# Cross-attention scores of a decoder layer: each head's product on its own 32 rows of the array

## The diff under test

Both kinds of score products now contract the 32 rows of their own head alone. A slot no longer serves one head, but two: for the row maxima one query tile of two heads, for the exponentials half of the keys of two heads; matmuls of the two heads alternate and write different banks. The zeros in `kx` are still written, and the number of matmuls and of their columns is as before.

```diff
+        def head_of(s, e):
+            return 2 * (s // 2) + e
+        def exp_bank(j, e):
+            return bank[2 + 2 * e + j]
...
-                    pair = 2 + 2 * (n % 2)
-                    for j in range(2):
-                        act.activation(pt[:, n % (2 * GH), 512 * j:512 * j + 512], bank[pair + j][:, :], ACT.Exp)\
+                    j = g % 2
+                    for e in range(2):
+                        slot = (GH * i + head_of(g, e)) % (2 * GH)
+                        act.activation(pt[:, slot, 512 * j:512 * j + 512], exp_bank(j, e)[:, :], ACT.Exp)\
                             .then_inc(exp_done, 1)
...
-            def scores(i, g):
+            def scores(i, s):
                 b, a = i // NG, i % NG
-                for q in range(QT):
-                    n = 2 * (GH * i + g) + q
+                for e in range(2):
+                    n = 2 * (GH * i + s) + e
+                    g, q = head_of(s, e), s % 2
+                    rows = slice(32 * g, 32 * g + 32)
                     behind = 4 if n < 2 * GH else 2
                     if n >= behind:
                         pe.wait_ge(max_done, n - behind + 1)
-                    pe.matmul(score_bank(n)[:, :], qx_t[:, a, (2 * b + q) * P:(2 * b + q + 1) * P],
-                              kx[:, a, g, b * SK:(b + 1) * SK], start=True, stop=True).then_inc(s_ready, 1)
+                    pe.matmul(score_bank(n)[:, :], qx_t[rows, a, (2 * b + q) * P:(2 * b + q + 1) * P],
+                              kx[rows, a, g, b * SK:(b + 1) * SK], start=True, stop=True).then_inc(s_ready, 1)
...
-                pair = 2 + 2 * (n % 2)
-                for j in range(2):
-                    pe.matmul(bank[pair + j][:, :], ident_b[:, :],
+                for e in range(2):
+                    pe.matmul(exp_bank(j, e)[:, :], ident_b[:, :],
                               mbias_t[:, 2 * j:2 * j + 2, :].rearrange("p k q -> p (k q)"),
                               start=True, stop=False, skip_group_check=True)
-                    for k in range(2):
-                        at = b * SK + (2 * j + k) * P
-                        mm = pe.matmul(bank[pair + j][:, k * S:(k + 1) * S], kx[:, a, g, at:at + P],
-                                       qm_t[:, i % 2, :], start=False, stop=(k == 1), skip_group_check=True)
+                for k in range(2):
+                    at = b * SK + (2 * j + k) * P
+                    for e in range(2):
+                        g = head_of(s, e)
+                        rows = slice(32 * g, 32 * g + 32)
+                        mm = pe.matmul(exp_bank(j, e)[:, k * S:(k + 1) * S], kx[rows, a, g, at:at + P],
+                                       qm_t[rows, i % 2, :], start=False, stop=(k == 1), skip_group_check=True)
```

More of the change, by code:

```diff
@@ L679, in turn_negmax, with scores_t @@
                 mm.then_inc(turn_full, 1)
-            def scores_t(i, g):
+            def scores_t(i, s):
                 b, a = i // NG, i % NG
-                n = GH * i + g
+                n, j = GH * i + s, s % 2
                 pe.wait_ge(turn_free, full(f"qm{i}"))
@@ L1005, in _, with row_max @@
             context_values(0)
-            def row_max(i, g):
+            def row_max(i, s):
                 b, a = i // NG, i % NG
-                for q in range(QT):
-                    n = 2 * (GH * i + g) + q
+                for e in range(2):
+                    n = 2 * (GH * i + s) + e
                     dve.wait_ge(s_ready, n + 1)
@@ L1012, in row_max @@
                         dve.wait_ge(max_done, n - 3)
-                    h = GH * a + g
+                    h, q = GH * a + head_of(s, e), s % 2
                     dve.tensor_tensor_reduce(junk[:, n % 4, :], score_bank(n)[:, :], mbias[:, q, :], 1.0, LOWEST,
```

## The computation

```python
query, key_h, value = split(q @ wq.T + bq), split(k @ wk.T + bk), split(v @ wv.T + bv)
scores = einsum('bhqd,bhkd->bhqk', query, key_h) / sqrt(8)
scores = where(mask == 0, -1e9, scores)
x = einsum('bhqk,bhkd->bhqd', softmax(scores), value)
x = layernorm(x_in + x @ wo.T + bo)
```

## The kernel as it stood

| | before |
|---|---|
| time, median of 3 runs (lowest to highest) | 190.14 us (188.53 to 190.48) |
| span of the profiled execution | 185.6 us |
| TensorE matmul, busy | 158.0 us (85%) |
| TensorE weight load, busy | 124.0 us (67%) |
| VectorE, busy | 141.8 us (76%) |
| ScalarE, busy | 105.7 us (57%) |
| GpSimd, busy | 77.1 us (42%) |
| chain that ended last | PE 53%, DMA 14%, VectorE 12%, issue 9% |
| granted clock of TensorE, 45 to 150 us | 1.00 of full speed in each stretch |

### Profiler output for the unedited kernel

How to read it: one execution, slowest core, us unless ns; L and a number is a source line. 1 busy time by engine, 2 the same in 40 slices (tenths; PEclk the granted TensorE clock), 3 DMA queues, 4 the chain that set the end, 5 groups by cost and what they waited for, 6 DMA issues and landing times.

```text
span 185.6 us, 3591 instructions
## 1 busy us (share of the span) xinstructions
PE 158.0 (85%) x1166; PEld 124.0 (67%) x1166; DVE 141.8 (76%) x417; ACT 105.7 (57%) x227; POOL 77.1 (42%) x80
## 2 busy tenths in 40 slices
PE   6992793299789999998989989999898699999960
PEld 5471782187556675665656567798697599999940
DVE  4598997097887676687876934597899999889873
ACT  6850032003636473658586858999567388868810
POOL 8839310000121200018282829166765365645521
PEclk9999589759999999999999999999999999999996
DMA  4756499996000000000000000070000052010000
GB/s 146 266 193 238 132 202 165 252 428 298 0 0 4 0 0 5 2 0 4 0 0 0 4 2 0 5 225 1 2 5 0 3 167 63 0 32 2 2 0 28
DMA packets 4108, 13.33 MB, mean 72 GB/s; under 512 B 449, under 2 KB 1242, under 8 KB 3834
## 3 DMA queue, kind: packets, MB, share of 16 engines
q1 hardware_dynamic: 4090, 13.11, 23.0%
HBM read 11.13 MB, written 1.85 MB: 70 GB/s over the span
## 4 chain that ended last, share of the span: by engine, by line
PE 53%; DMA 14%; DVE 12%; issue 9%; POOL 5%; ACT 3%; SPq 2%; POOLq 0%; DVEq 0%; ACTq 0%
PE bank L770 11%; PE bank L788 10%; PE bank L670 8%; DMA kx<-heads 7%; PE bank L690 6%; PE bank L695 6%; PE bank L711 5%; DMA region_m<-mask 5%; DVE region_j L1014 2%; PE bank L678 2%; POOL region_n L349 2%; POOL qx L401 1%; PE bank L553 1%; DMA heads<-region_p 1%; DVE qx L1028 1%
## 5 line engine op out<-in xcount | busy, mean ns | idle before, releaser
L485 ACT ACTIVATE region_p<-bank 128x512 f32<-128x512 f32 x64 | 35.0, 606 | 39.7 <-PE bank L695 39.6
L1014 DVE CUSTOM_DVE_ANT_0 region_j<-bank,mbias 128x512 bf16<-128x512 f32 x64 | 41.4, 687 | 15.7 <-PE bank L670 15.3
L788 PE MATMUL bank<-qx,kx 128*128 128x256 f32 x192 | 34.2, 286 | 1.1 <-POOL qx L401 0.8
L695 PE MATMUL bank<-qm_t,kx 128*128 128x256 f32 x128 | 33.7, 374 | 0.0
L770 PE MATMUL bank<-qx_t,kx 128*128 128x256 f32 x192 | 33.7, 288 | 0.0
L670 PE MATMUL bank<-kx,qx_t 128*128 128x512 f32 x64 | 25.8, 471 | 5.7 <-DMA kx<-heads 5.6
L788 PEld LDWEIGHTS bank<-qx,kx 128*128 128x128 f32 x192 | 27.8, 191 | 1.8 <-POOL qx L401 1.2
L770 PEld LDWEIGHTS bank<-qx_t,kx 128*128 128x128 f32 x192 | 27.2, 191 | 0.7 <-ACT region_p L517 0.3
L695 PEld LDWEIGHTS bank<-qm_t,kx 128*128 128x128 f32 x128 | 25.0, 196 | 1.6
L690 PE MATMUL bank<-mbias_t,ident_b 128*128 128x512 bf16 x64 | 24.9, 390 | 0.1
L374 POOL TENSOR_TENSOR kx<-w1s,kx 128x512 fp32r<-128x512 f32 x8 | 10.5, 1307 | 32.5 <-ACT kx L440 32.5
(11 more groups left out here) (147 smaller groups left out, 270.8 us busy)
## 6 DMA issues: line engine op xcount, KB each, us to landing
w1s<-w SPq DMA_DIRECT2D x1, 2304.0 KB, 18.2
w2s<-w SPq DMA_DIRECT2D x1, 2304.0 KB, 23.3
region_p<-weights SPq DMA_DIRECT2D x8, 256.0 KB, 3.7
heads<-region_p SPq DMA_DIRECT2D x3, 512.0 KB, 4.2
kx<-heads SPq DMA_DIRECT2D x4, 384.0 KB
region_p<-ctx_w SPq DMA_DIRECT2D x1, 640.0 KB, 6.4
region_m<-mask SPq DMA_DIRECT2D x1, 512.0 KB, 9.3
region_x<-x_t_w SPq DMA_DIRECT2D x1, 320.0 KB, 3.2
```

The costliest lines, as they stand in the source:

```text
L485: act.activation(pt[:, n % (2 * GH), 512 * j:512 * j + 512], bank[pair + j][:, :], ACT.Exp)\
L695: mm = pe.matmul(bank[pair + j][:, k * S:(k + 1) * S], kx[:, a, g, at:at + P], qm_t[:, i % 2, :], start=False, stop=(k == 1), skip_group_c ...
L788: mm = pe.matmul(bank[4 + n % 3][:, 0:S], lhs[2 * o + 1][:, w], rhs[:, u % 4, :], start=(hc == 0 and k == 0), stop=(hc == HC - 1 and k == 2))
L1014: dve.tensor_tensor_reduce(junk[:, n % 4, :], score_bank(n)[:, :], mbias[:, q, :], 1.0, LOWEST, ALU.add, ALU.max, rowmax[:, 2 * b + q, h:h ...
```

## Forecast, written ahead of the run

TensorE was taken to set the pace in the cross-attention steps, with VectorE limiting the gain: 0.8 x 7 = 5.6 us less, a little given back at the FFN start, 190.1 - 5 = 185 us, range 179 to 191.5.

## Measured

Slower: a run takes 5.0% more time than it did.

| | before | after |
|---|---|---|
| time, median of 4 runs (lowest to highest) | 189.53 us (188.53 to 190.48) | 197.18 us (196.77 to 198.53) |
| ratio, 95% interval | | 1.050 (1.044 to 1.056) |
| span of the profiled execution | 185.6 us | 195.6 us |
| mean granted clock of TensorE | 0.954 | 0.881 |

What follows compares the result with a forecast made beforehand.

Steps and rivals of the forecast that it cites:

- Neighbours on other rows overlap: Cross-attention slots: matmuls on different 32-row groups and banks run together, so two score matmuls cost one, 0.47 to 0.23 us.
- The overlap takes 0.45 us from a slot: Cross-attention slot: score pair 0.47 to 0.23 us, four 256-column products 0.45 to about 0.23; 14 us from 32 slots.
- A step falls from 8.5 to 7.7 us: Cross-attention step: only part of the 1.8 us saved reaches the end, 0.8 x 7 = 5.6 us less.
- VectorE's chain at the seam of two steps: Between steps: eight maxima, 5.5 us a step, plus negated maximum, copy and outputs; the chain crosses to TensorE and back.
- The way to the other side: Slots: neighbours don't overlap, two pauses of 0.16 us at mask/product changes; 10 us more, 200 us; slower by over 1% 0.18.

## Afterwards

### Why the prediction was wrong

The prediction was 185 us, with 179 to 191.5 as its range; the kernel took 197.2, 5.0% more than before.

**The main cause: the clock.** The prediction took every stage at full clock without saying so. In the changed kernel the granted clock stayed at half, 1.2 GHz, from about 36 to 70 us, and two steps of the attention took 12.4 and 14.6 us in place of 9.0 and 8.8: 9.2 of the 10.0 us by which the profiled spans (185.6 and 195.6 us) differ. Three runs show that the 32-row products do it, in the first steps. With the new order kept but all products on 128 rows the kernel took 187.5 us, ratio 0.994, and the clock was full from the first step on. With 32 rows only from the fourth of the eight steps on it took 187.5 us, ratio 0.999, at full clock in the first two steps and in the later ones alike. With TensorE busy at full clock right up to the first scores, the changed kernel lost the clock 3.5 us later and was still 8.7 us slower than the kernel before treated the same way. The page of before had the hint: it shows a clock of half just ahead of these steps, while the keys came in, and full behind it. What TensorE did while it came back were the score products themselves, with small matmuls between them, and the former are what the change replaced.

**Neighbours on other rows overlap: right.** Two score matmuls last 0.50 us together, one alone 0.49 to 0.50. The Trainium skill ("TensorE: Matmul & The Clock Gate", Part 3) says that matmuls in distinct row groups run concurrently; the trace agrees with these numbers.

**The overlap takes 0.45 us from a slot: wrong, by its size.** At full clock a slot went from 1.40 to 1.33 us. The forecast put the changes between the 128-row masks and the 32-row products at nothing: the first 32-row weights aren't loaded while a mask streams (0.42 us of idle weight load in each of 16 slots, none with 128 rows), and the mask after a pair starts only as the pair ends. A score pair by itself takes 0.44 us and not 0.23, the four products 0.34 and not 0.23, the masks 0.53 and not 0.46. One more round of changes per slot, put in by moving the score pair between the masks, added 0.17 us net, while the same move on 128 rows added 0.02. The 0.11 us that the four products lose is not at a change from 128 rows; its cause wasn't looked for. The Trainium skill ("TensorEngine Tiling (Array Packing)", Key Properties) says that a change of the tiling mode drains the engine; the trace agrees: the mask behind a pair starts 0.44 us after it, which is nearly the 0.49 to 0.50 us that one such product lasts.

**A step falls from 8.5 to 7.7 us: wrong.** The four later steps take 36.65 us, before 36.63. The 8.5 us was also the shortest step of the kernel before; the other six of its first seven lasted 8.8 to 10.0. In that step (now 8.60 us, before 8.52) the slots gained 0.03 to 0.07 us where nothing stands between. One slot lost 0.10, where the second score of a pair waits for VectorE and so runs alone, 0.61 us behind the first (the wait itself is old: 1.3 us in four steps before, 1.7 after); another lost 0.14, where a transpose on 128 rows stands ahead of the pair. The prediction had VectorE's chain at the seam of two steps as the limit that leaves 0.8 us a step. In the other three of the four steps the chain of waits does end on VectorE, but it did so before the change too (9.04, 9.10 and 9.97 us, now 8.96, 9.03 and 10.06); the step of 8.5 us from which the forecast started is the one of the four where it does not. Since the slots gained next to nothing, no run shows how short VectorE would let a step be.

**The way to the other side: near in time, wrong in its mechanism.** It said 200 us if neighbours did not overlap and each slot paid two pauses of 0.16 us. The pauses came, at about the size named (0.32 us a slot; 0.07 before the products and 0.23 behind the pair were measured), but together with the overlap, and with the 0.11 us between the products the two nearly cancelled: at full clock the change neither gains nor loses. Making "no overlap" and "pauses" one case, and "overlap without pauses" the other, was the error in the argument. That the time came out near 200 is luck: it came from the clock, which stood in neither.

Still open is how much each of the two kinds of products does to the clock: with 32 rows for the exponentials alone the kernel took 190.35 us, ratio 1.007, so neither the whole of the loss nor none, and in its profiled execution, the longest of ten, the clock was at half for most of the second step (12.93 us). The reverse, 32 rows for the maxima alone, wasn't tried.

### What to carry to other kernels

Before matmuls are packed into parts of the array, look where the clock comes back after a wait, and what does it: here the stage in which it came back had to keep its full-array matmuls, and packing from the fourth of the eight steps on did no harm, though it gained nothing either. Full clock at the start of the packed stage was not enough; why the later steps, with the same packed slots and with value products on all 128 rows between them, kept it isn't shown. Price packed and unpacked matmuls by the distance from group to group, not by their overlap: where packed groups alternate with full ones, one more round trip added 0.17 us, and 0.39 of the 0.46 us that the overlap would save in a slot was lost at the changes and between the packed products. And check by steps: a span that is 5% longer held four steps whose sum was the same to 0.02 us.

### What the runs showed of the hardware that was not expected

TensorE can show as busy without a break and stay at half clock: in the changed kernel it was busy 14.56 us of 14.56 between 55.0 and 69.6 us, all at 0.50. The clock rose at about 70 us, after 24 value products on all 128 rows had run from 66.9 to 69.6 us, and the same 32-row slots ran at 1.00 from there to the end of the attention, with value products in every step. And full clock at the start is no protection: with 44 more matmuls put before the first scores, the clock of the changed kernel was full until 43.6 us and then fell, after 3.5 us in which the engine was busy 3.50 us with 32-row pairs and small full-array matmuls in turn.
